# One bias-and-evacuate of q and k by ScalarE, and the halves exchanged for the rotation by DMA

**Profile.** How to read it: one execution, slowest core, us unless ns; L and a number is a source line. 1 busy time by engine, 2 the same in 40 slices (tenths; PEclk the granted TensorE clock), 3 DMA queues, 4 the chain that set the end, 5 groups by cost and what they waited for, 6 DMA issues and landing times.

```text
span 904.9 us, 15510 instructions
## 1 busy us (share of the span) xinstructions
PE 821.4 (91%) x5064; PEld 500.4 (55%) x5064; DVE 617.9 (68%) x1043; ACT 666.0 (74%) x1408; POOL 556.6 (62%) x454
## 2 busy tenths in 40 slices
PE   6579898999979889999999889899999889999966
PEld 4136565667446546666646446576646536676622
DVE  4697878777776867787716867577816867775335
ACT  3768888889828789898808789698918878895236
POOL 1776868668527759686707669586806749683005
PEclk7889999999999999999999999999999999999988
DMA  6520201000100001000000001000000001000000
GB/s 210 186 71 24 70 25 47 1 1 2 47 1 1 1 1 47 2 1 1 1 1 1 1 10 39 3 2 1 1 1 2 0 1 48 1 1 1 1 1 23
DMA packets 11345, 19.92 MB, mean 22 GB/s; under 512 B 1152, under 2 KB 4224, under 8 KB 11264
## 3 DMA queue, kind: packets, MB, share of 16 engines
q1 hardware_dynamic: 11264, 18.91, 6.2%
HBM read 16.81 MB, written 2.10 MB: 21 GB/s over the span
## 4 chain that ended last, share of the span: by engine, by line
PE 53%; ACT 21%; DVE 11%; issue 8%; POOL 5%; DMA 1%; POOLq 0%; ACTq 0%; DVEq 0%; SPq 0%
PE t_bank L928 12%; PE q_bank L867 11%; PE k_bank L867 10%; PE s_bank L867 7%; PE ctx_bank L867 7%; ACT prob L532 5%; PE t_bank L867 3%; ACT swapped L486 2%; ACT swapped L488 2%; ACT pT_split L508 2%; ACT arena L582 1%; DVE v_split L665 1%; ACT arena L493 1%; POOL swapped L416 1%; DVE arena L659 1%
## 5 line engine op out<-in xcount | busy, mean ns | idle before, releaser
L423 POOL TENSOR_TENSOR rotated<-swapped,turned 128x512 f32<-128x512 f32 x128 | 176.9, 1382 | 86.3 <-issue 75.2
L416 POOL TENSOR_TENSOR swapped<-swapped,cos_sin 128x512 f32<-128x512 f32 x128 | 169.9, 1327 | 62.3 <-ACT swapped L488 61.7
L678 DVE TENSOR_TENSOR pT_split<-t_bank,pT_split 128x512 f16<-128x512 f32 (+1 forms) x192 | 115.0, 599 | 131.4 <-ACT pT_split L508 131.4
L928 PEld LDWEIGHTS t_bank<-weigh,prob 128*128 128x128 f32 x1280 | 168.4, 192 | 32.0 <-issue 10.0
L928 PE MATMUL t_bank<-weigh,prob 128*128 128x128 f32 x1280 | 178.7, 279 | 6.3 <-issue 2.8
L508 ACT ACTIVATE pT_split<-t_bank 128x512 f16<-128x512 f32 (+1 forms) x192 | 100.4, 527 | 106.4 <-PE t_bank L928 104.8
L532 ACT ACTIVATE prob<-s_bank,neg_max 128x512 f32<-128x512 f32 (+3 forms) x256 | 130.9, 520 | 16.2 <-DVE neg_max L691 16.1
L867 PE MATMUL s_bank<-k_split,q_split 128*128 128x512 f16 (+3 forms) x768 | 127.3, 302 | 10.8 <-POOL q_split L428 10.8
L867 PE MATMUL ctx_bank<-pT_split,v_split 128*128 128x512 f16 (+3 forms) x768 | 114.8, 299 | 1.9 <-DVE pT_split L678 1.9
L691 DVE TENSOR_REDUCE neg_max<-s_bank 128x1 f32<-128x512 f32 (+3 forms) x256 | 108.3, 480 | 1.4 <-PE s_bank L916 0.6
L867 PE MATMUL t_bank<-w_split,h_split 128*128 128x512 f16 x384 | 93.4, 385 | 11.5 <-DVE v_split L665 10.4
(11 more groups left out here) (128 smaller groups left out, 1278.6 us busy)
## 6 DMA issues: line engine op xcount, KB each, us to landing
residual<-in_wqkvT SPq DMA_DIRECT2D x9, 512.0 KB, 4.9
x_in<-in_xT SPq DMA_DIRECT2D x4, 512.0 KB, 4.9
arena<-in_woT SPq DMA_DIRECT2D x1, 2048.0 KB, 11.8
residual<-in_xT SPq DMA_DIRECT2D x4, 512.0 KB, 3.9
out_T<-residual SPq DMA_DIRECT2D x8, 256.0 KB, 2.2
arena<-in_wqkvT SPq DMA_DIRECT2D x3, 512.0 KB, 7.7
residual<-in_wmod SPq DMA_DIRECT2D x1, 1024.0 KB, 10.2
residual<-in_wmod SPq DMA_DIRECT2D x1, 512.0 KB, 6.0
```

Of the source, the lines that this page charges most:

```text
L416: nc.gpsimd.tensor_tensor(swapped[:, i], swapped[:, i], cos_sin[:, 1], ALU.mult).then_inc(rope_sin, 1)
L423: nc.gpsimd.tensor_tensor(rotated[:, j % 2, i], swapped[:, i], turned[:, i], ALU.add).then_inc(rope_done, 1)
L678: nc.vector.tensor_tensor(pT_split[:, 1, cols], bank[:, 0:w], pT_split[:, 0, cols], ALU.subtract).then_inc(t_free, 1)
L928: last = nc.tensor.matmul(bank[:, o:o + P], prob[:, j % 2, S_OFF[qt] + kt * P:S_OFF[qt] + (kt + 1) * P], weigh[:, j % 2, qt], start=True, ...
```

**Old kernel.**

| what | value |
|---|---|
| time, median of 3 (lowest, highest) | 907.74 us (907.48, 911.79) |
| profiled execution: its time, its span | 906.73 us, 904.9 us |
| TensorE matmul busy | 821.4 us (91%) |
| ScalarE busy | 666.0 us (74%) |
| VectorE, GpSimd busy | 617.9 us (68%), 556.6 us (62%) |
| TensorE and ScalarE busy from 30 to 240 us | 185.86 and 175.73 of 210 us |
| TensorE's mean granted clock | 0.977 of full speed |
| ScalarE, one half of an exchange (64x512 f32) | 683 or 680 ns, 256 of them |
| GpSimd, sine product and sum (128x512 f32) | 1327 and 1382 ns on average, 128 of each |
| chain that ended last | TensorE 53%, ScalarE 21%, VectorE 11%, issue 8%, GpSimd 5% |

**Reference program.**

```python
def apply_rope(x):
    cos = jnp.concatenate([jnp.cos(freqs)] * 2, -1)
    sin = jnp.concatenate([jnp.sin(freqs)] * 2, -1)
    x1, x2 = (x[..., :D // 2], x[..., D // 2:])
    rotated = jnp.concatenate([-x2, x1], axis=-1)
    return x * cos[None, None] + rotated * sin[None, None]

q = apply_rope(heads(hidden_states @ Wq.T + bq))
k = apply_rope(heads(hidden_states @ Wk.T + bk))
scores = jnp.einsum('bhqd,bhkd->bhqk', q, k) / jnp.sqrt(HEAD_DIM)
weights = softmax(causal(scores))
context = jnp.einsum('bhqk,bhkd->bhqd', weights, v)
x = x + ga * (merged(context) @ Wo.T + bo)
# then the FFN: x + gb * (rms_norm(relu(h @ w1.T) ** 2) @ w2.T)
```

**Modification.** ScalarE adds the bias in one operation of 128 partitions that writes `biased` in SBUF. For each of q and k SyncE then issues two DMAs, which copy 64 partitions (128 KB) each from `biased` to the other half of `swapped`. GpSimd waits for both to land, and writes its sine product straight into `rotated`. VectorE waits, as before, for ScalarE's evacuation. SyncE's program now follows the schedule of steps, unrolled: its loads for later quads, the stores of `y_out`, the wait for these stores and the load of the next residual stand in one order with the exchanges.

```diff
+        biased = sb("biased", [P, 2, S], F32)
+        swap_landed = [sem("q_swap_landed"), sem("k_swap_landed")]
 # SyncE
+            def store_y(b):
+                for m in (1, 0) if last(b) else (0, 1):
+                    sp.wait_ge(y_done[m], b + 1)
+                    sp.dma_start(out[m, :, b * S:(b + 1) * S], y_out[:, m]).then_inc(out_stored, 16)
+                sp.wait_ge(out_stored, b * (16 * DC) + 16 * DC)
+            def swap_halves(n, i, evacuated, fresh):
+                sp.wait_ge(evacuated, n + 1)
+                if not fresh:
+                    sp.wait_ge(rope_sin, n * 2 + (i - 1))
+                half = HD // 2
+                for to, of in ((0, half), (half, 0)):
+                    sp.dma_start(swapped[to:to + half, i], biased[of:of + half, i]).then_inc(swap_landed[i], 16)
+            def quad(g, b, h_lead, h_lag, uses, norm=None, first=False, drain=False):
+                for j in range(J):
+                    n = g * J + j
+                    if isinstance(g, int) and g < QUADS - 1:
+                        before_step(g, j)
+                    if runs(first, drain, j)[0]:
+                        swap_halves(n, 0, q_swap, first and j == 0)
+                        swap_halves(n, 1, k_swap, first and j == 0)
+            def before_step(g, j):
+                if j == 2 and g < 2:
+                    load_x(g + 2)
+                if j == 3 and g < 2:
+                    load_w(g + 2)
...
+            def ffn(b, uses):
+                store_y(b)
+                if not last(b):
+                    load_residual(b + 1)
...
+            schedule(sp, quad, out_product, norm_step, ffn, unrolled=True)
 # GpSimd
-                        pool.wait_ge(swapped_in, n + 1)
-                        nc.gpsimd.tensor_tensor(swapped[:, i], swapped[:, i], cos_sin[:, 1], ALU.mult).then_inc(rope_sin, 1)
+                        pool.wait_ge(swap_landed[i], n * 32 + 32)
+                        if not (first and j < 2):
+                            pool.wait_ge((q_lo, k_lo)[i], n - 1)
+                        nc.gpsimd.tensor_tensor(rotated[:, j % 2, i], swapped[:, i], cos_sin[:, 1], ALU.mult).then_inc(rope_sin, 1)
                         if i == 0 and normalise:
                             weigh_rows(n, 1 - j % 2)
                         pool.wait_ge(rope_sin, n * 2 + (i + 1))
                         pool.wait_ge(cos_done, n + 1)
-                        if i == 1 and not (first and j < 2):
-                            pool.wait_ge(k_lo, n - 1)
-                        nc.gpsimd.tensor_tensor(rotated[:, j % 2, i], swapped[:, i], turned[:, i],
+                        nc.gpsimd.tensor_tensor(rotated[:, j % 2, i], rotated[:, j % 2, i], turned[:, i],
                                                 ALU.add).then_inc(rope_done, 1)
 # ScalarE
-            def swap_halves(n, i, psum_done, done, h, fresh):
-                half = HD // 2
+            def evacuate(n, i, psum_done, done, h, fresh):
                 act.wait_ge(psum_done, n + 1)
                 if not fresh:
-                    act.wait_ge(rope_done, n * 2 + (i - 1))
-                nc.scalar.activation(swapped[0:half, i], qk_bank[i][half:HD, :], ACT.Identity,
-                                     bias=bias_qk[half:HD, i, column(h)])
-                nc.scalar.activation(swapped[half:HD, i], qk_bank[i][0:half, :], ACT.Identity,
-                                     bias=bias_qk[0:half, i, column(h)]).then_inc(done, 1)
+                    act.wait_ge(swap_landed[i], n * 32)
+                nc.scalar.activation(biased[:, i], qk_bank[i][:, :], ACT.Identity,
+                                     bias=bias_qk[:, i, column(h)]).then_inc(done, 1)
```

More of the change, by code:

```diff
@@ L230, in second_norm, with schedule @@
             return Norm(b + B, b, x_mid, h2_split, SB, CB)
-        def schedule(eng, quad, out_product, norm_step, ffn):
+        def schedule(eng, quad, out_product, norm_step, ffn, unrolled=False):
             for q in range(3):
@@ L249, in schedule @@
             batch(0, LOOP_BASE, PIECES)
-            with eng.Fori(1, B - 1) as b:
-                batch(b, b * BATCH_USES + (LOOP_BASE + PIECES), 0)
+            if unrolled:
+                for b in range(1, B - 1):
+                    batch(b, b * BATCH_USES + (LOOP_BASE + PIECES), 0)
+            else:
+                with eng.Fori(1, B - 1) as b:
+                    batch(b, b * BATCH_USES + (LOOP_BASE + PIECES), 0)
             b, g = B - 1, B * QUADS
@@ L319, in load_wmod, with load_ternary @@
                     .then_inc(wmod_loaded[part], 16)
+            def load_ternary(piece):
+                if piece < 2:
+                    rows = wfc.rearrange("(c p) n -> p c n", p=P)[:, piece * QT:(piece + 1) * QT]
+                    sp.dma_start(tern_raw[piece % 2].rearrange("p (c n) -> p c n", c=QT), rows)\
+                        .then_inc(tern_loaded[piece % 2], 16)
+                else:
+                    sp.dma_start(tern_raw[piece % 2], wproj[(piece - 2) * P:(piece - 1) * P, :])\
+                        .then_inc(tern_loaded[piece % 2], 16)
@@ new lines, in load_residual @@
+            def load_residual(b):
+                sp.dma_start(x_res, xT[:, :, b * S:(b + 1) * S].rearrange("c p n -> p c n")).then_inc(xres_loaded, 16)
+            def store_y(b):
[10 more added lines that the diff above has]
+                    sp.dma_start(swapped[to:to + half, i], biased[of:of + half, i]).then_inc(swap_landed[i], 16)
@@ new lines, in norm_step @@
+            def norm_step(step, norm, uses):
+                pass
+            def quad(g, b, h_lead, h_lag, uses, norm=None, first=False, drain=False):
[6 more added lines that the diff above has]
+                        swap_halves(n, 1, k_swap, first and j == 0)
@@ new lines, in before_step @@
+            def before_step(g, j):
[3 more added lines that the diff above has]
+                    load_w(g + 2)
+                if j == 2 and g == 2:
+                    sp.wait_ge(ln_summed, B - 1)
+                    sp.wait_ge(ln_squared, DC * B)
+                    load_ternary(0)
+                if j == 3 and g == 2:
+                    sp.wait_ge(w_hi, 3 * QUADS)
+                    sp.wait_ge(w_lo, 3 * QUADS)
+                    load_ternary(1)
+                    load_residual(0)
@@ L321, in _, with out_product @@
+            def out_product(b, uses):
+                if isinstance(b, int) and b == 0:
+                    for piece in range(2, PIECES):
+                        sp.wait_ge(tern_cast, piece - 1)
+                        load_ternary(piece)
+            def ffn(b, uses):
+                store_y(b)
+                if not last(b):
+                    load_residual(b + 1)
             sp.dma_start(c_sb[:, :], cT).then_inc(c_loaded, 16)
@@ L411, in quad @@
                         norm_step(j, norm, uses)
-                    for i, (swapped_in, cos_done) in enumerate(((q_swap, q_cos), (k_swap, k_cos))):
+                    for i, cos_done in enumerate((q_cos, k_cos)):
                         if not project:
                             break
-                        pool.wait_ge(swapped_in, n + 1)
-                        nc.gpsimd.tensor_tensor(swapped[:, i], swapped[:, i], cos_sin[:, 1], ALU.mult).then_inc(rope_sin, 1)
+                        pool.wait_ge(swap_landed[i], n * 32 + 32)
+                        if not (first and j < 2):
+                            pool.wait_ge((q_lo, k_lo)[i], n - 1)
+                        nc.gpsimd.tensor_tensor(rotated[:, j % 2, i], swapped[:, i], cos_sin[:, 1], ALU.mult).then_inc(rope_sin, 1)
                         if i == 0 and normalise:
@@ L512, in quad @@
                         if use == 0 and project:
-                            swap_halves(n, 0, q_psum, q_swap, h_lead + j, first and j == 0)
+                            evacuate(n, 0, q_psum, q_swap, h_lead + j, first and j == 0)
                     if project:
-                        swap_halves(n, 1, k_psum, k_swap, h_lead + j, first and j == 0)
+                        evacuate(n, 1, k_psum, k_swap, h_lead + j, first and j == 0)
                     if split:
```

**Predicted.** The prediction took TensorE to bound plain steps, with ScalarE just behind. It summed 907.7 us less 13 us from ScalarE's relief plus 20 us of DMA waits (18 behind FFNs, 2 early) to about 915 us, range 897 to 931.

**Outcome.** New time over old: 1.0495, so slower.

| | before | after |
|---|---|---|
| time, median (lowest, highest) | 908.50 us (907.48, 911.79) | 953.69 us (951.00, 957.95) |
| ratio to the kernel before, 95% interval | | 1.0495 [1.0444, 1.0547] |
| span of the profiled execution | 904.9 us | 948.9 us |
| TensorE busy, idle within the span | 821.4, 83.5 us | 830.3, 118.6 us |
| ScalarE busy | 666.0 us | 572.9 us |

What follows compares the result with a forecast made beforehand.

Steps and rivals of the forecast that it cites:

- the loss behind the FFNs: Behind each FFN the exchange queues behind y_out stores and residual load; GpSimd starts about 6 us late, 18 us over three batches.
- the cost of the exchange in plain steps: In plain steps an exchange takes 2.5 us, 1.8 us net; GpSimd's slack (15.88 us busy of 20) should hide it.
- ScalarE's relief: TensorE wins idle time ScalarE causes: 0.15 us a step, some 8 us, plus 5 us in the first 240 us.
- The loads ahead of early exchanges: In the early part, loads of weights ahead of the first exchanges may add 2 us.
- The other side: If the load doesn't delay the exchange: about 3 us lost behind an FFN, ScalarE returns 18 us, near 898 us.

**Why the prediction was wrong.**

It said 915 us, slower than 907.74, and the kernel took 953.69 us. The direction and the place of the largest loss were right. Two steps failed most: the loss behind the FFNs was put too small, and the cost of the exchange in plain steps was put at nothing. Two smaller terms were off as well.

- **The main cause: the exchange of the first step behind each FFN stands in SyncE's program after the stores of `y_out`, the wait for them and the residual load.** The prediction named this and gave it 6 us for each of three batches, 18 us. It cost 11.3, 10.7 and 11.9 us, 33.9 us in all by the trace. With nothing changed but the two exchanges issued ahead of the stores and the load, the kernel took 927.38 us instead of 953.69, and these three steps lost 1.4 us together. So the order is worth 26 us by the medians and 30 to 34 us by the traces, the largest single part of the slowdown. The mechanism was right; the size of this term was not.
- **Why 6 us was 11.** The prediction added 2.2 us for the store and 3.9 us for the load, as if the exchange landed with the load. First, the load itself took 5.1 us, and the exchange has its own time: behind the first FFN 2.6 us passed from the end of `y_out` to the exchange's issue, and another 5.7 us to its landing, so GpSimd idled 8.29 us and TensorE 8.69 us. With the residual load alone moved behind the exchanges, the exchange landed 2.95 us after its issue, and the kernel took 945.48 us. The trace thus agrees with the Trainium skill, "DMA: Bandwidth & Descriptors", Queues, rings and completion order, by which a queue's descriptors are taken in ring order on each DMA engine.
- Second, **a wait that long also slows what follows it.** After 8.2 us without a matmul the granted clock was 0.50 for 6 us, 1.2 GHz of 2.4: eight transposes took 2.05 us instead of 1.13, six matmuls of q 2.77 instead of 1.46, some 3 us in this batch. With 32 more matmuls put into the wait the transposes took 1.16 us and the kernel 945.64 us, 8 us less, though GpSimd waited just as long in the three places (25.8 us against 25.6). The prediction had no term for it, which put it at nothing. The Trainium skill, "TensorE: Matmul & The Clock Gate", What's actually happening, says that the throttled clock is the default and that activity releases it, with two levels; the rows show the same two, 0.50 and 1.00.
- **What ScalarE's relief is worth: 13 us predicted, 7.7 us measured.** The change did take 93 us off ScalarE (98 us predicted; its evacuation of 128 partitions took 0.69 us, not 0.60). With one evacuation and no exchange at all, so that the rotation used the wrong half, the kernel took 899.51 us against 907.25, a ratio of 0.9906 [0.9878, 0.9933]. Both parts of the term came out smaller: 3.5 us in the first 230 us, where 5 us were put, and 4.6 us behind, where 8 us were put (0.15 us a step, which makes 6.6 us for the 44 steps behind 240 us and 9.6 us for all 64). In plain steps TensorE was busy 20.00 of 20 us with ScalarE at 19.02 us and again with ScalarE at 15.69 us: the reasoning that ScalarE mostly ran beside a full TensorE was right.
- **That GpSimd's slack would hide the DMA in plain steps held only in part, and this step failed beside the first.** One DMA landed in 2.3 us and both halves of an exchange 2.8 us after the first was issued (median), near the estimate of 2.5, and GpSimd had 4 us of 20 to spare. Most of the wait was indeed slack: GpSimd idled 105.5 us before its two rotation operations after 190 us in the kernel with the exchange first, and 100.8 us in the kernel without exchanges. But its program is in order: what follows the sine product, `weigh` and q's low part, is what TensorE waits for, and comes later with it. Between the kernel with the exchange first and the one without any, 0.26 us a step builds up, 12.9 us over the last 49 steps, where the prediction put nothing. TensorE's waits for `weigh` and for q's low part are 13.0 us in the one and 3.6 us in the other; what makes up the other 3.5 us was not isolated.
- **The loads ahead of early exchanges: 2 us predicted, 6.7 us in the trace by the third of the 64 steps.** The first exchange queued behind a 2 MB load and landed after 6.8 us, and TensorE waited 7.85 us for a sum that GpSimd makes behind it. The three other kernels with the same program up to there were 6.7 to 11.1 us late, the kernel without exchanges 0.3 us. Some of this is regained: 2.2 us are left by the fifteenth step. That the load is the cause rests on the trace; no run moved it.
- **The other side** that the prediction described, with a loss of 3 us behind each FFN and 18 us from ScalarE, near 898 us, did not come about even with the exchange moved ahead: 927 us. With the load alone out of the way, which was its condition, the three steps still lost 7.9, 7.2 and 8.7 us, not 3.

From kernel to kernel by the spans of the profiled executions: 6.8 us gained by ScalarE's relief (904.9 to 898.1), 20.4 us lost to the exchanges in the early and plain steps (to 918.5 with the exchange first), 30.4 us lost to the order behind the FFNs (to 948.9). By the medians the three are 7.7, 27.9 and 26.3 us (907.25, 899.51, 927.38, 953.69): the profiled execution with the exchange first was the fastest of its four, so the last two sizes are known only to some 7 us. The split between the early and the plain steps is from step times and was not tested by a run of its own.

**What to carry to other kernels.**

Work moved from an engine onto a DMA takes over the place in the issuing engine's program: list all that stands ahead of it there, waits above all, and count the whole of it, the issue, the queue and the DMA's own landing, from the event that it now hangs on. Average slack of the engine that waits does not hide all of it when an in-order program puts what the bounding engine needs behind that wait: here 0.26 us a step came through. And a stall of TensorE is priced with the clock that follows it: here 8.7 us of idling cost about 11.3.

**What the runs showed of the hardware.**

The clock also fell after a short gap. With the 32 matmuls added, one later exchange landed late and TensorE idled 1.89 us before a step's transposes; the next 4 us ran at a mean of 0.66, and that step came 3.6 us later. In the kernel after, a gap of 1.75 us before the same kind of step left the clock at 1.00. So did, in the kernel with the 32 matmuls, the gap of 3.05 us right behind them:

```profile
397.50:401.50 4.00, 4.00 (x18) 2.69 (x19) 1.29 (x2) 1.52 (x3) 3.92 (x4) 0.66 0.00 0
```

```profile
440.20:446.00 5.80, 5.79 (x37) 4.09 (x38) 2.89 (x5) 3.04 (x6) 4.79 (x4) 1.00 0.20 45
```

```profile
355.70:361.00 5.30, 5.26 (x34) 3.85 (x35) 2.54 (x4) 2.51 (x5) 4.83 (x4) 1.00 0.16 38
```

The first and the last row are of the kernel with added matmuls, the second of the kernel after. So the length of the one gap does not tell by itself whether the clock falls; what else decides it, these runs don't show.

The late exchanges of plain steps go with instruction fetches. The profile shows 43 fetches of 16 KB on the queue q8 in the kernel after. From the thirteenth step on, the steps right behind the FFNs left out, the 16 exchanges with such a fetch in their time landed 3.3 us after their issue at the median and 4.2 us at most, the 82 others after 2.8 us and at most 3.5 us. Both long waits above, of 1.89 and 1.75 us, follow an exchange with a fetch in its time. No run changed the fetches, so this is seen and not tested.
